# Largest deviation of h2: a maximum and a minimum of four sequences on VectorE in place of ScalarE's difference

## The chip, the cores and the metric

One Trainium2 chip, of which the kernel uses one core. The core has a matrix engine (TensorE, PE in the rows), a vector engine (VectorE, DVE), an activation engine (ScalarE, ACT), a general one (GpSimd, POOL) and a queue engine (SyncE, SP). Each runs its own list of instructions in order, and they wait for each other by semaphores. The metric is device time in microseconds (us); lower is better.

## The reference, cut to what matters

A language model layer on 64 sequences of 128 tokens, 256 features wide. A hash of neighbouring token numbers picks a row of an embedding table, a projection makes `h`, one attention block and one quantised feed-forward block follow:

```python
h = tok(x)                                   # gather, projection, scale
h = h + attn(layernorm(h))                   # 8 heads; this h is h2 in the kernel
h = h + ffn(layernorm(h))

def act_qdq(x):                              # first step of ffn
    scale = jnp.maximum(jnp.max(jnp.abs(x)) / 32767.0, 1e-12)
    return jnp.clip(jnp.round(x / scale), -32768.0, 32767.0) * scale
```

The first step of `ffn` needs one number of all tokens: the largest magnitude of the normalised `h2`. For one token that is the largest `|h2 - mean|` times the token's `1 / std`, and the kernel takes the maximum of these over all tokens.

## The kernel before, in words

The kernel has three blocks, with a barrier between them: `prepare` (constants, folded weights, hash), `attention`, and `feed_forward`. Attention takes its 64 sequences in 16 groups of four (`GS = 4`). A sequence is one slot of a software pipeline: `slot(g, s, par)` is written once for each engine, with `n = g * 4 + s` and `s` from 0 to 3, and each engine does in slot `n` what it owes to sequences `n`, `n - 1`, `n - 2` and so on. The groups 2 to 11 run in a loop of two groups, the others are written out; two more groups of slots behind the last one empty the pipeline. The order inside a slot is written by hand and is what the engines follow.

In one slot, TensorE makes the scores of sequence `n` (L605), turns the normalised values of `n - 2` (L613), turns the probabilities of `n - 1` (L624, which waits for `exped`), projects the output of `n - 2` (L633) and multiplies probabilities with values (L647) in two halves. Between these stand up to three front units, `front[0]`, `front[1]`, `front[2]`: small products for the next groups, with `front[2]` between the two halves of L647. In slots with `s = 0` there is no `front[0]`.

ScalarE, in the same slot: eight exponentials of sequence `n - 1` (L759), the high half of the turned output (L764), the copy of `front[0]`, the copy of the turned probabilities (L770, which waits for L624), the copies of `front[1]` and `front[2]` (L701 to L732), and as its last instruction the difference `dev = mean - h2` of sequence `n - 4` (L777).

VectorE, in the same slot: the residual sum `h2` of `n - 3` (L927), the reciprocal of the sums of `n - 2` (L932, which waits for L647), the normalised values `o_s` (L939, for which L613 waits), the statistics of `h2` (L942), bias added to the scores (L947), the low half of the turned output (L951, which waits for L764), the row maxima (L955), work for the next groups in slots 0 and 3, the maximum of `|dev|` of sequence `n - 5` (L969), the mean and variance (L974), and once per group two small copies into the tables `dev_max` (L977) and `mean_var` (L980). GpSimd makes `rstd` of `h2` from `mean_var` (L846, L848).

At the start of the third block `input_scale` multiplies `dev_max` by `rstd` (L1553), takes the maximum over the tokens (L1555), and makes from it the scale with which all products of the feed-forward block begin.

Of the kernel before, what the change touches and what calls it, by code (L numbers as in the profile page):

```python
# [5 lines left out]
ALU = mybir.AluOpType  # L6
ACT = mybir.ActivationFunctionType
F32 = mybir.dt.float32
# [5 lines left out]
AX_X = mybir.AxisListType.X  # L14
RMAX = bass.bass_isa.ReduceOp.max

P = 128
NSEQ = 64
GS = 4
# [4 lines left out]
DM = 256  # L24
# [33 lines left out]
def build(nc, x, emb, proj, scale, w_qk, w_v, w_out, b_out, conv, w_gate, w_up, w_down, out):  # L58

    with ExitStack() as keep:  # L60
        def sb(name, shape, dt):
            return keep.enter_context(nc.sbuf_tensor(name, shape, dt))


        t = {}
        t["ident32"] = sb("ident32", [P, P], F32)
        t["wup"] = sb("wup_hl", [P, 2, DT, FF], F16)
        t["wgate"] = sb("wgate_hl", [P, 2, DT, FF], F16)
        t["wdown"] = sb("wdown_hl", [P, 2, FT, DM], F16)
        t["big"] = sb("big", [P, NG * NCH * CW], I16)  # L70
        t["mean_var"] = sb("mean_var", [P, NSEQ, 2], F32)
        t["rstd"] = sb("rstd2", [P, NSEQ], F32)
        t["dev_max"] = sb("dev_max", [P, NSEQ], F32)
        h2 = t["big"][:, 0:NSEQ * DM * 2].bitcast(F32).rearrange("p (n f) -> p n f", f=DM)
        h2_d = nc.dram_tensor("h2_scratch", [P, NSEQ * DM], F32, kind="Internal").ap()
        h2_saved = keep.enter_context(nc.semaphore("h2_saved"))
        with ExitStack() as attn:
            def sba(name, shape, dt):
                return attn.enter_context(nc.sbuf_tensor(name, shape, dt))
            a = {}  # L80
            a["ident16"] = sba("ident16", [P, P], F16)
            a["rows"] = sba("rows", [P, NSEQ], U32)
            a["emb_rows"] = sba("emb_rows", [P, 2, GS, ED], F32)
            a["pt"] = sba("pt_hl", [P, 2, DM], F16)
            a["g"] = sba("g_hl", [P, 2, HP, P], F16)
            a["mv"] = sba("mv_hl", [P, 2, DM], F16)
            a["wo"] = sba("wo_hl", [P, 2, DT, DM], F16)
            a["bias"] = sba("pos_bias", [P, 2, HP, P], F32)
            a["bout"] = sba("bout_row", [P, DM], F32)
            a["h_scale"] = sba("h_scale", [P, 1], F32)  # L90
            a["x_scale"] = sba("x_scale", [P, 1], F32)
            a["minus_half"] = sba("minus_half", [P, GS], F32)
            a["eps"] = sba("eps", [P, GS], F32)

            W = FF * DM // P
            free = t["big"][:, NSEQ * DM * 2:]
            a["raw"] = [free[:, 2 * i * W:2 * (i + 1) * W].bitcast(F32) for i in range(3)]
            a["levels"] = free[:, 6 * W:7 * W]
            a["steps"] = sba("steps", [P, 3, FF * DM // P // WBLK], F32)
            a["inv_steps"] = sba("inv_steps", [P, 3, FF * DM // P // WBLK], F32)  # L100
            a["quant"] = attn.enter_context(nc.semaphore("quant"))
            prepare(nc, t, a, x, emb, proj, scale, w_qk, w_v, w_out, b_out, conv, w_gate, w_up, w_down)
            attention(nc, t, a, emb, h2, h2_d, h2_saved)
        feed_forward(nc, t, h2, h2_d, h2_saved, out)
# [267 lines left out]
def is_seq(n):  # L372

    return not isinstance(n, int) or 0 <= n < NSEQ


def wait(eng, sem, value):

    if not isinstance(value, int) or value > 0:
        eng.wait_ge(sem, value)  # L380


def attention(nc, t, a, emb, h2, h2_d, h2_saved):
# [5 lines left out]
    with ExitStack() as ctx:  # L389
        def sb(name, shape, dt):  # L390
            return ctx.enter_context(nc.sbuf_tensor(name, shape, dt))

        def sem(name):
            return ctx.enter_context(nc.semaphore(name))
# [20 lines left out]
        oT_hl = sb("oT_hl", [P, 2, 2, DT * P], F16)  # L415
        bn2 = sb("bn2", [P, GS, 6], F32)
        mv2 = sb("mv2", [P, GS, 2], F32)
        dev = sb("dev", [P, 2, DM], F32)
        dm4 = sb("dm4", [P, GS], F32)
        var2 = sb("var2", [P, GS], F32)  # L420
        row_numbers = sb("row_numbers", [P, 2, GS], U32)

# [27 lines left out]
        h2_done = sem("h2_done")  # L450
        stats2 = sem("stats2")
        aggr2 = sem("aggr2")
        dev_done = sem("dev_done")
        dev_maxed = sem("dev_maxed")
        mv_moved = sem("mv_moved")
        dev_moved = sem("dev_moved")
        rstd2_step = sem("rstd2_step")

        ffw_turned = sem("ffw_turned")
# [235 lines left out]
        def _(act):  # L695
# [56 lines left out]
            def slot(g, s, par):  # L752
                n = g * GS + s
                front = front_units(g, s, par)
                if is_seq(n - 1):
                    b = (s + 1) % 2
                    act.wait_ge(maxed, n)
                    for q in range(H):
                        last = act.activation(lg[:, b, q, :], lg[:, b, q, :], ACT.Exp, bias=row_max[:, b, q:q + 1])  # L759
                    last.then_inc(exped, 1)  # L760
                if is_seq(n - 2):
                    act.wait_ge(o_turned, n - 1)
                    wait(act, projected, n - 3)
                    act.mul(oT_hl[:, s % 2, 0, :], ps_y[:, 0:DM], SC_O).then_inc(o_high, 1)  # L764
                if front and front[0]:
                    front[0]()
                if is_seq(n - 1):
                    act.wait_ge(p_turned, n)
                    wait(act, mixed, n - 2)
                    act.copy(pT[:, b, :, :].rearrange("p (u q) j -> p u (q j)", u=2), ps_p[:, :, :]).then_inc(p_copied, 1)  # L770
                for unit_read in front[1:]:
                    unit_read()
                if is_seq(n - 4):

                    act.wait_ge(aggr2, n - 3)
                    wait(act, dev_maxed, n - 5)
                    act.activation(dev[:, s % 2, :], h2[:, n - 4, :], ACT.Identity, bias=mv2[:, s % GS, 0:1],  # L777
                                   scale=-1.0).then_inc(dev_done, 1)

            def front0():  # L780
                copy_raw(0)
# [94 lines left out]
        def _(dve):  # L876
# [42 lines left out]
            def slot(g, s, par):  # L919
                n = g * GS + s  # L920
# [42 lines left out]

                if is_seq(n - 3):
                    dve.wait_ge(stats2, n - 2)
                if is_seq(n - 5):

                    dve.wait_ge(dev_done, n - 4)
                    dve.tensor_reduce(dm4[:, (s + 3) % GS:(s + 3) % GS + 1], dev[:, (s + 1) % 2, :], AX_X, ALU.max,  # L969
                                      apply_absolute_value=True).then_inc(dev_maxed, 1)  # L970
                if s == 3 and is_seq(n + 2 * GS):
                    aggr_h(g + 2)
                if is_seq(n - 3):
                    dve.bn_aggr(mv2[:, m, :], bn2[:, m, :]).then_inc(aggr2, 1)  # L974
                if is_seq(n - 5) and s == 0:
                    dve.wait_ge(dev_maxed, n - 4)
                    dve.tensor_copy(t["dev_max"][:, bass.ts(g - 2, GS)], dm4[:, :]).then_inc(dev_moved, 1)  # L977
                if is_seq(n - 3) and s == 2:
                    dve.wait_ge(aggr2, n - 2)
                    dve.tensor_copy(t["mean_var"][:, bass.ts(g - 1, GS), :], mv2[:, :, :]).then_inc(mv_moved, 1)  # L980

            def front0():
                split_raw(0, 0)
# [552 lines left out]
def input_scale(nc, ctx, t, c, a_tok, turned, ident):  # L1536

    tok = ctx.enter_context(nc.sbuf_tensor("x_tok", [P, NSEQ], F32))
    mx = ctx.enter_context(nc.sbuf_tensor("x_mx", [P, 1], F32))
    gx = ctx.enter_context(nc.sbuf_tensor("x_gx", [P, 1], F32))
    step = ctx.enter_context(nc.semaphore("x_step"))
    spread = ctx.enter_context(nc.semaphore("x_spread"))
    rstd = t["rstd"]

    def pe_part(pe):
        pe.wait_ge(step, 2)
        pe.transpose(turned, mx[:, :].to_broadcast([P, P]), ident).then_inc(spread, 1)  # L1550

    def dve_part(dve):
        dve.tensor_tensor(tok[:, :], t["dev_max"][:, :], rstd[:, :], ALU.mult).then_inc(step, 1)  # L1553
        dve.wait_ge(step, 1)
        dve.tensor_reduce(mx[:, :], tok[:, :], AX_X, ALU.max).then_inc(step, 1)  # L1555
        dve.wait_ge(spread, 1)
        dve.tensor_reduce(gx[:, :], turned, AX_X, ALU.max).then_inc(step, 1)
        dve.wait_ge(step, 3)
        dve.tensor_scalar(c["s_x"], gx[:, :], 1.0 / QMAX, TINY, ALU.mult, ALU.max).then_inc(step, 1)
        dve.wait_ge(step, 4)  # L1560
        dve.reciprocal(c["k_x"], c["s_x"]).then_inc(step, 1)
        dve.wait_ge(step, 5)
        dve.tensor_scalar(a_tok[:, :], rstd[:, :], c["k_x"], None, ALU.mult).then_inc(step, 1)
        dve.wait_ge(step, 6)
    return pe_part, dve_part
# [100 lines left out]
```

## Time and profile before

| | us |
|---|---|
| median of three runs | 1084.72 (1081.08 to 1085.91) |
| the profiled execution, its time | 1083.38 |
| the profiled execution, its span (first to last instruction) | 1081.6 |
| busy in the span: PE, DVE, ACT, POOL | 945.6, 841.4, 702.3, 201.6 |

The span of the profiled execution splits, by the timeline, into the preparation and the first front units (to 61 us), the slots of attention (to 524 us) and the feed-forward block (from 529 us). Busy time counts instructions that run, not those that wait.

### The profile page before, as it was taken

How to read it: one execution, taken by the hardware profiler on the slowest of the kernel's cores; microseconds unless marked ns; L12 is line 12 of the kernel's file. 1: busy time of each engine (PE TensorE's matmuls, PEld its weight loads, DVE VectorE, ACT ScalarE, POOL GpSimd, SP SyncE). 2: the span in 40 equal slices, each digit the busy share in tenths (PEclk: the TensorE clock that was granted, in tenths of full speed). 3: DMA queues.
4: the chain of work that ended last, by engine and by line, in shares of the span. 5: the costliest groups of instructions: out<-in, count | busy, mean ns of one | idle time of the engine just before them, and what ended most of it. 6: DMA issues, size and time to landing. Idle time of an engine off the chain costs nothing.

```text
span 1081.6 us, 19908 instructions
## 1 busy us (share of the span) xinstructions
PE 945.6 (87%) x6628; PEld 645.8 (60%) x6628; DVE 841.4 (78%) x1329; ACT 702.3 (65%) x1131; POOL 201.6 (19%) x222
## 2 busy tenths in 40 slices
PE   4578888888888988888399999999988999589998
PEld 4367777777777777777244444444433444278887
DVE  4867777777777777776367776999978999978885
ACT  1467777777777777776033335888878999733432
POOL 4423333233332323100000000333320000000000
PEclk9699999999999999999599999999989999889999
DMA  6000000000000000000156667888855666656762
GB/s 225 6 6 26 26 26 25 24 24 24 13 15 22 23 25 25 21 21 21 39 184 246 227 244 250 292 288 281 278 194 185 204 191 201 235 207 224 240 235 78
DMA packets 62122, 138.50 MB, mean 128 GB/s; under 512 B 22209, under 2 KB 33793, under 8 KB 61953
## 3 DMA queue, kind: packets, MB, share of 16 engines
q1 hardware_dynamic: 59600, 135.64, 36.8%
q0 software_dynamic: 2048, 2.10, 1.0%
q8 instruction: 24, 0.39, 0.1%
q10 hardware_dynamic: 432, 0.22, 0.1%
q14 instruction: 18, 0.14, 0.0%
HBM read 65.59 MB, written 68.16 MB: 124 GB/s over the span
## 4 chain that ended last, share of the span: by engine, by line
PE 30%; DMA 7%; ACT 4%; DVE 3%; issue 3%; POOL 2%; SPq 1%; DVEq 0%; POOLq 0%; ACTq 0%
PE ps_c L1640 18%; PE ps_c L1294 12%; DMA work<-gate_scratch 6%; POOL work L1388 2%; ACT work L1347 1%; ACT work L1350 1%; DVE big L1426 1%; ACT wgate_hl L1353 1%; DMA work<-level_scratch 1%; SPq L1207 1%; DVE big L1451 0%; DVE xq_hl L1495 0%; DMA work<-work 0%; DMA level_scratch<-work 0%; DVE wgate_hl L1468 0%
## 5 line engine op out<-in xcount | busy, mean ns | idle before, releaser
L1640 PE MATMUL ps_c<-xq_hl,wup_hl 128*128 (+1 forms) x1152 | 257.1, 384 | 9.2 <-DVE amax L1421 4.6
L1640 PEld LDWEIGHTS ps_c<-xq_hl,wup_hl 128*128 128x128 f16 x1152 | 112.3, 99 | 153.1 <-DVE amax L1421 10.5
L759 ACT ACTIVATE lg<-lg,row_max 128x128 f32<-128x128 f32 x512 | 155.8, 390 | 0.2
L647 PEld LDWEIGHTS ps_o<-v_aug,pT 128*128 128x128 f32 x1024 | 127.8, 193 | 23.3 <-ACT pT L770 12.6
L647 PE MATMUL ps_o<-v_aug,pT 128*128 128x33 f32 x1024 | 132.4, 275 | 3.3 <-ACT pT L770 1.1
L1294 PE MATMUL ps_c<-wdown_hl,work 128*128 128x256 f16 x1152 | 127.4, 274 | 7.5 <-DVE work L1502 7.5
L1640 PE MATMUL ps_c<-xq_hl,wgate_hl 128*128 (+1 forms) x576 | 127.2, 385 | 7.0 <-DVE xq_hl L1406 7.0
L1294 PEld LDWEIGHTS ps_c<-wdown_hl,work 128*128 128x128 f16 x1152 | 113.4, 99 | 21.5 <-issue 7.8
L624 PE MATMUL ps_probs<-ident,lg 128*128 128x128 f32 x512 | 75.1, 293 | 50.3 <-ACT lg L759 50.3
L1316 ACT COPY big<-ps_c 128x1536 f32<-128x1536 f32 x32 | 46.1, 1440 | 96.6 <-PE ps_c L1640 96.6
L1640 PEld LDWEIGHTS ps_c<-xq_hl,wgate_hl 128*128 128x128 f16 x576 | 57.0, 99 | 77.0 <-DVE xq_hl L1406 7.3
L1360 ACT CAST work<-xq_hl 128x1536 f16<-128x1536 int16 x32 | 47.1, 1472 | 81.8 <-DVE xq_hl L1495 81.8
L624 PEld LDWEIGHTS ps_probs<-ident,lg 128*128 128x128 f32 x512 | 59.4, 149 | 68.0 <-ACT lg L759 67.9
L770 ACT COPY pT<-ps_probs 128x1024 f32<-128x1024 f32 x64 | 64.8, 1012 | 40.9 <-PE ps_probs L624 40.9
L1388 POOL TENSOR_SCALAR work<-work 128x1536 uint16<-128x1536 f32 x32 | 47.1, 1473 | 233.2 <-ACT work L1326 148.9
L947 DVE TENSOR_TENSOR lg<-ps_scores,pos_bias 128x1024 f32<-128x1024 f32 x64 | 78.2, 1223 | 5.3 <-PE ps_scores L605 2.8
L955 DVE TENSOR_REDUCE row_max<-lg 128x8 f32<-128x1024 f32 x64 | 77.4, 1209 | 0.1
L605 PE MATMUL ps_scores<-xT,qT 64*128 64x128 f32 x1024 | 75.5, 288 | 1.4 <-DVE wdown_hl L1013 1.4
L1414 DVE TENSOR_REDUCE amax<-big 128x1536 f32 (+1 forms) x32 | 56.1, 1752 | 22.4 <-ACT big L1316 22.1
L932 DVE RECIPROCAL inv_sum<-ps_o 128x8 f32<-128x8 f32 x64 | 13.2, 206 | 69.7 <-PE ps_o L647 69.0
L605 PEld LDWEIGHTS ps_scores<-xT,qT 64*128 64x128 f32 x1024 | 63.1, 190 | 4.8 <-DVE wdown_hl L1013 1.6
L1433 DVE CUSTOM_DVE_ANT_0 wgate_hl<-wgate_hl,work,acc_p 128x1536 int16<-128x1536 int16 x31 | 56.4, 1818 | 6.6 <-POOL work L1388 6.4
(189 smaller groups left out, 1535.7 us busy)
## 6 DMA issues: line engine op xcount, KB each, us to landing
gate_scratch<-big SPq DMA_DIRECT2D x32, 768.0 KB, 3.3
work<-gate_scratch SPq DMA_DIRECT2D x32, 768.0 KB, 4.4
level_scratch<-work SPq DMA_DIRECT2D x32, 384.0 KB, 2.6
work<-level_scratch SPq DMA_DIRECT2D x32, 384.0 KB, 3.4
qu_scratch<-work SPq DMA_DIRECT2D x32, 384.0 KB, 2.5
xq_hl<-qu_scratch SPq DMA_DIRECT2D x16, 768.0 KB, 5.6
h_scratch<-big SPq DMA_DIRECT2D x16, 512.0 KB, 2.6
xq_hl<-h_scratch SPq DMA_DIRECT2D x16, 512.0 KB, 6.4
```

The source lines that it names most:

```text
L605: last = pe.matmul(ps_s[:, parity, pair * P:(pair + 1) * P], qT[r, par, pair, s * P:(s + 1) * P], xT[r, par, s * P:(s + 1) * P], start=Tru ...
L624: last = pe.transpose(ps_p[:, q // HP, q % HP * P:(q % HP + 1) * P], lg[:, b, q, :], t["ident32"][:, :])
L647: last = pe.matmul(ps_o[:, h * (DV + 1):(h + 1) * (DV + 1)], pT[:, b, q, :], v_aug[:, par if s else 1 - par, (s - 1) % GS, h, :], start=Tr ...
L759: last = act.activation(lg[:, b, q, :], lg[:, b, q, :], ACT.Exp, bias=row_max[:, b, q:q + 1])
L770: act.copy(pT[:, b, :, :].rearrange("p (u q) j -> p u (q j)", u=2), ps_p[:, :, :]).then_inc(p_copied, 1)
L947: dve.tensor_tensor(lg[:, b, :, :].rearrange("p (u q) j -> p u (q j)", u=2), ps_s[:, :, :], a["bias"][:, :, :, :].rearrange("p u q j -> p ...
L955: dve.tensor_reduce(row_max[:, b, :], lg[:, b, :, :], AX_X, ALU.max, negate=True).then_inc(maxed, 1)
L1294: last = pe.matmul(ps_c[b % 2][:, s // 2, s % 2 * DM:(s % 2 + 1) * DM], o_hl[:, b % 2, xh, k * GT + s * P:k * GT + (s + 1) * P], t["wdown" ...
L1388: pool.tensor_scalar(lv[:, ch, :], sig, 65536.0, 1.0, ALU.mult, ALU.mult).then_inc(levelled, 1)
L1414: dve.tensor_reduce(amax[:, bass.ts(m, 1)], staged[:, b * NCH + ch, :], AX_X, ALU.max, apply_absolute_value=True).then_inc(g_maxed, 1)
L1433: dve.tensor_tensor_reduce(mag[:, ch, :], mag[:, ch, :], lv[:, ch, :], 1.0, 0.0 if first(m) else acc_p[:, 1 - ch:2 - ch], ALU.mult, ALU.ma ...
L1640: last = pe.matmul(ps[:, f, :], w[:, wh, k, cols], xq[:, xh, k, tok], start=i == 0, stop=i == len(terms) - 1)
```

## The change

ScalarE's difference `dev`, the maximum of its magnitude, and the copy of it leave the slots. In their place VectorE reduces `h2` itself, four sequences in one instruction: the maximum at the end of the slot with `s = 2` of the following group, the minimum at the end of the slot with `s = 1` of the group after that. `input_scale` then takes the larger of (maximum - mean) and (mean - minimum) of each token, with three more small operations on 128x64. A wait for the statistics, which stood ahead of the removed maximum, gets an empty semaphore step of its own.

```diff
-        t["dev_max"] = sb("dev_max", [P, NSEQ], F32)
+        t["h_top"] = sb("h_top", [P, NSEQ], F32)
+        t["h_bottom"] = sb("h_bottom", [P, NSEQ], F32)
...
-        dev = sb("dev", [P, 2, DM], F32)
-        dm4 = sb("dm4", [P, GS], F32)
...
-                if is_seq(n - 4):
-
-                    act.wait_ge(aggr2, n - 3)
-                    wait(act, dev_maxed, n - 5)
-                    act.activation(dev[:, s % 2, :], h2[:, n - 4, :], ACT.Identity, bias=mv2[:, s % GS, 0:1],
-                                   scale=-1.0).then_inc(dev_done, 1)
...
                 if is_seq(n - 3):
                     dve.wait_ge(stats2, n - 2)
-                if is_seq(n - 5):
-
-                    dve.wait_ge(dev_done, n - 4)
-                    dve.tensor_reduce(dm4[:, (s + 3) % GS:(s + 3) % GS + 1], dev[:, (s + 1) % 2, :], AX_X, ALU.max,
-                                      apply_absolute_value=True).then_inc(dev_maxed, 1)
+                    dve.sem_inc(stats_wait, 1)
                 if s == 3 and is_seq(n + 2 * GS):
                     aggr_h(g + 2)
                 if is_seq(n - 3):
                     dve.bn_aggr(mv2[:, m, :], bn2[:, m, :]).then_inc(aggr2, 1)
-                if is_seq(n - 5) and s == 0:
-                    dve.wait_ge(dev_maxed, n - 4)
-                    dve.tensor_copy(t["dev_max"][:, bass.ts(g - 2, GS)], dm4[:, :]).then_inc(dev_moved, 1)
                 if is_seq(n - 3) and s == 2:
                     dve.wait_ge(aggr2, n - 2)
                     dve.tensor_copy(t["mean_var"][:, bass.ts(g - 1, GS), :], mv2[:, :, :]).then_inc(mv_moved, 1)
+                    dve.tensor_reduce(t["h_top"][:, bass.ts(g - 1, GS)], h2[:, bass.ts(g - 1, GS), :], AX_X,
+                                      ALU.max).then_inc(topped, 1)
+                if s == 1 and is_seq((g - 2) * GS):
+                    dve.tensor_reduce(t["h_bottom"][:, bass.ts(g - 2, GS)], h2[:, bass.ts(g - 2, GS), :], AX_X,
+                                      ALU.min).then_inc(bottomed, 1)
...
     def dve_part(dve):
-        dve.tensor_tensor(tok[:, :], t["dev_max"][:, :], rstd[:, :], ALU.mult).then_inc(step, 1)
+        mean = t["mean_var"][:, :, 0]
+        dve.tensor_tensor(tok[:, :], t["h_top"][:, :], mean, ALU.subtract).then_inc(near, 1)
+        dve.tensor_tensor(below[:, :], mean, t["h_bottom"][:, :], ALU.subtract).then_inc(near, 1)
+        dve.wait_ge(near, 2)
+        dve.tensor_tensor(tok[:, :], tok[:, :], below[:, :], ALU.max).then_inc(near, 1)
+        dve.wait_ge(near, 3)
+        dve.tensor_tensor(tok[:, :], tok[:, :], rstd[:, :], ALU.mult).then_inc(step, 1)
```

## Rows read from the trace of the kernel before

**Rows 1.** The page: busy us of each engine, share of the span, instructions.
```profile
PE 945.6 (87%) x6628; PEld 645.8 (60%) x6628; DVE 841.4 (78%) x1329; ACT 702.3 (65%) x1131; POOL 201.6 (19%) x222
```

**Rows 2.** Waits of TensorE, 89 to 495 us: us in total, times, longest.
```profile
PE ps_probs L624 <- ACT lg L759: 48.2, 56, 1.2
```

**Rows 3.** Timeline of ScalarE: start, us, instruction; slots without and with `dev`.
```profile
75.56 2.43 ACT L759 ACTIVATE lg<-lg,row_max 128x128 f32<-128x128 f32 x8
...
82.28 2.44 ACT L759 ACTIVATE lg<-lg,row_max 128x128 f32<-128x128 f32 x8
...
103.46 2.43 ACT L759 ACTIVATE lg<-lg,row_max 128x128 f32<-128x128 f32 x8
...
110.18 0.50 ACT L777 ACTIVATE dev<-big,mv 128x256 f32<-128x256 f32 x1
110.58 2.44 ACT L759 ACTIVATE lg<-lg,row_max 128x128 f32<-128x128 f32 x8
```

**Rows 4.** Timeline, all engines, one slot (s = 2); in brackets the wait ahead.
```profile
213.63 1.09 PE L624 MATMUL ps_probs<-ident,lg 128*128 128x128 f32 x8 [0.65 <-ACT lg L759]
...
216.74 0.60 PE L567 MATMUL ps_front<-xT_hl,g_hl 128*128 128x512 f16 x2
...
217.38 0.60 ACT L725 ACTIVATE qT<-ps_front 128x512 f32<-128x512 f32 x1 [1.01 <-PE ps_front L567]
...
220.76 1.09 PE L624 MATMUL ps_probs<-ident,lg 128*128 128x128 f32 x8 [0.71 <-ACT lg L759]
```

**Rows 5.** Groups of ScalarE's instructions, 89 to 495 us: count, busy us, mean ns.
```profile
L777 ACT ACTIVATE dev<-big,mv 128x256 f32 (+1 forms) x57 | 28.6, 502 | 0.0
```

**Rows 6.** Timeline of TensorE, line 624, from s = 0 to s = 1, twice.
```profile
113.07 1.09 PE L624 MATMUL ps_probs<-ident,lg 128*128 128x128 f32 x8 [1.12 <-ACT lg L759]
120.27 1.09 PE L624 MATMUL ps_probs<-ident,lg 128*128 128x128 f32 x8 [0.92 <-ACT lg L759]
...
198.20 1.97 PE L624 MATMUL ps_probs<-ident,lg 128*128 128x128 f32 x8 [1.12 <-ACT lg L759]
...
206.70 1.09 PE L624 MATMUL ps_probs<-ident,lg 128*128 128x128 f32 x8 [0.92 <-ACT lg L759]
```

**Rows 7.** Stretches: PE, PEld, DVE, ACT, POOL busy, granted clock, DMA share, GB/s.
```profile
199.00:200.00 1.00, 1.00 (x7) 0.94 (x6) 1.00 (x2) 0.00 (x0) 0.13 (x1) 0.50 0.00 0
```

**Rows 8.** Timeline of VectorE, from s = 1 to the start of s = 3.
```profile
208.42 0.41 DVE L969 TENSOR_REDUCE dm<-dev 128x1 f32<-128x256 f32 x1
208.75 0.17 DVE L974 BATCH_NORM_AGGREGATE mv<-bn 128x2 f32<-128x6 f32 x1
...
211.12 0.21 DVE L932 RECIPROCAL inv_sum<-ps_o 128x8 f32<-128x8 f32 x1 [1.67 <-PE ps_o L647]
...
213.88 0.42 DVE L951 SCALAR_TENSOR_TENSOR oT_hl<-ps_y,oT_hl 128x256 f16<-128x256 f32 x1 [0.43 <-ACT oT_hl L764]
214.22 1.21 DVE L955 TENSOR_REDUCE row_max<-lg 128x8 f32<-128x1024 f32 x1
215.35 0.41 DVE L969 TENSOR_REDUCE dm<-dev 128x1 f32<-128x256 f32 x1
...
218.19 0.21 DVE L932 RECIPROCAL inv_sum<-ps_o 128x8 f32<-128x8 f32 x1 [1.56 <-PE ps_o L647]
```

**Rows 9.** Lines 977 and 1432 by themselves: count, ns min/median/max, first and last start.
```profile
L977 DVE COPY dev_max<-dm x16: 169/170/172, 117.4 to 523.9; 128x4 f32 x10, 128x4 f32<-128x4 f32 x6
...
L1432 DVEq EVENT_SEMAPHORE  x32: 49/50/50, 674.9 to 805.0; - x32
```

**Rows 10.** Timeline, end of attention and start of the feed-forward block.
```profile
522.71 0.17 DVE L974 BATCH_NORM_AGGREGATE mv<-bn 128x2 f32<-128x6 f32 x1
...
523.45 1.01 POOL L848 TENSOR_TENSOR rstd<-var,minus_half 128x4 f32<-128x4 f32 x1
...
529.39 0.23 DVE L1553 TENSOR_TENSOR x_tok<-dev_max,rstd 128x64 f32<-128x64 f32 x1 [5.31 <-PEq L389]
529.65 0.22 DVE L1555 TENSOR_REDUCE x_mx<-x_tok 128x1 f32<-128x64 f32 x1
```

More of the change, by code:

```diff
@@ L452, in attention @@
         aggr2 = sem("aggr2")
-        dev_done = sem("dev_done")
-        dev_maxed = sem("dev_maxed")
+        stats_wait = sem("stats_wait")
+        topped = sem("topped")
+        bottomed = sem("bottomed")
         mv_moved = sem("mv_moved")
-        dev_moved = sem("dev_moved")
         rstd2_step = sem("rstd2_step")
@@ L1541, in input_scale @@
     tok = ctx.enter_context(nc.sbuf_tensor("x_tok", [P, NSEQ], F32))
+    below = ctx.enter_context(nc.sbuf_tensor("x_below", [P, NSEQ], F32))
+    near = ctx.enter_context(nc.semaphore("x_near"))
     mx = ctx.enter_context(nc.sbuf_tensor("x_mx", [P, 1], F32))
```

## The prediction, made before the result was known

> **What bounds the kernel now.** I read the page first. TensorE is the busiest engine over the span, VectorE next, ScalarE third at 65% [rows 1]. By these shares alone the change takes work from an engine with room and gives it to one with less. Shares are averages, so I went to the waits inside the stretch that the change touches, the slots of attention. There TensorE has one wait that matters: in 56 slots it stands ahead of L624 until ScalarE's exponentials are done, 48.2 us in sum [rows 2]. So TensorE, though busy, doesn't set the pace here. The reader should see that an engine at 65% does.
>
> The timeline of one slot shows the ring that closes once per slot [rows 4]. TensorE turns the probabilities (L624), ScalarE copies them, TensorE does the first half of L647 and then `front[2]` (here L567, which ends at 217.34), ScalarE copies that (217.38, after a wait of 1.01 for it), does `dev`, does eight exponentials, and only then can TensorE start L624 again (220.76). ScalarE waits inside this ring only for TensorE's pieces of it, and TensorE only for ScalarE. From one L624 to the next it is 7.13 us. `dev` sits in the ring, directly ahead of the exponentials, which need nothing of it: it is in the way only because ScalarE runs in order.
>
> **What `dev` costs in the ring.** It starts at 110.18 and the exponentials at 110.58, so it pushes them back by 0.40 us [rows 3], less than its 502 ns [rows 5] since the next instruction starts before it has ended. The trace holds its own experiment: the first four slots have no `dev` yet. There the exponentials of s = 3 and the next s = 0 start at 75.56 and 82.28, 6.72 apart; the same two places one group later, with `dev`, at 103.46 and 110.58, 7.12 apart [rows 3]. Both readings give 0.40 us. 57 differences stand ahead of exponentials between 89 and 495 us [rows 5]; behind that, in the last three slots, TensorE no longer waits for ScalarE, and I count nothing. 57 x 0.40 = 22.8 us.
>
> Does anything else end later once 0.40 is gone? TensorE's waits ahead of L624 are 1.12 (s = 0), 0.92 (s = 1), 0.65 (s = 2) and 0.71 (s = 3) [rows 4, 6]. All exceed 0.40, so 0.25 to 0.72 remain and TensorE does not become the bound. VectorE's L951 waits 0.43 for ScalarE's L764 [rows 8], which comes right behind the exponentials and moves with them: that wait shrinks to 0.03. VectorE is then nearly level with the ring, but not on it, and what follows has more room, as worked out next. I take the full 0.40; the lower bound of 0.35 allows VectorE to be 0.05 late in each slot.
>
> **What the reductions cost.** No row shows a reduction of 128x4x256 of `h2`. The nearest is L955: also 1024 floats of a partition, also to a few maxima, 1.21 us, with the next instruction 1.13 behind its start (214.22 to 215.35) [rows 8]. The other bound is four times the 0.41 of the removed maximum over 256 [rows 8], 1.64, if every sequence paid its own start. I take 1.13 of VectorE's time for each, since elements and type are those of L955. What is given back is 0.33 in every slot for L969 (208.42 to 208.75) [rows 8].
>
> The minimum goes to the end of s = 1, ahead of a wait of 1.67 of L932 for TensorE; the maximum to the end of s = 2, ahead of a wait of 1.56 [rows 8]. Left over: 1.67 + 0.33 - 1.13 = 0.87 and 1.56 + 0.33 - 1.13 = 0.76. These waits end with L647, which hangs on the same L624 that VectorE's L951 follows, so the faster ring leaves them as they are. With 1.64 the rest is still 0.36 and 0.25. Cost 0: they hide in VectorE's waits for TensorE. Without that cover they would cost 32 x 1.13 = 36 us. L927, queued behind each reduction, comes 0.8 later, but its reader L613 also waits for `o_s`, which comes later still. Slots 0 and 3 receive nothing and lose 0.33, and once a group the copy to `dev_max` of 0.17 [rows 9].
>
> The empty semaphore step, 64 times: a like step on VectorE's queue takes 50 ns [rows 9]. Bounds 0 and 3.2 us; it stands ahead of the same waits, so I take 0.
>
> **What comes back at the clock.** In five slots with s = 0, of 14, L624 takes 1.97 us and not 1.09. The first is at 198.20, the others at 256.25, 314.30, 372.33 and 430.29. The granted clock behind the wait is 0.50, the 1.2 GHz level [rows 7]; before the fall TensorE stood idle for 1.12 us. From there to the L624 of s = 1 it takes 8.50 us and not 7.20 [rows 6]: 1.30 each, 6.5 in all. The waits of 0.92 in s = 1, 0.71 and 0.65 were never followed by such a fall. With 0.40 less, the longest wait is about 0.72, below all that were followed by one. I therefore expect none of the five. Bounds: 0 and 6.5 us gained; I take 6.5, since every wait that would remain is of the harmless size.
>
> **The ends.** Before, the last work ahead of the barrier is GpSimd's L848, 523.45 + 1.01 = 524.46, and VectorE starts again at 529.39 [rows 10]. After, L974 comes 0.33 earlier, at 522.38, then the copy of the means, then both last reductions with nothing left to hide them: 522.76 + 1.13 + 1.21 = 525.1, 0.6 later. Bounds 0 (the barrier hides it) and 1.6 (reductions of 1.64 each). `input_scale` gets three more operations, two of them side by side; a step there is 0.26 (529.39 to 529.65) [rows 10]: between 0.52 and 0.78, I take 0.7. The feed-forward block is otherwise untouched.
>
> **The sum.** 1083.38 - 22.8 - 6.5 + 0.6 + 0.7 = 1055.4 us for an execution like the profiled one. The median of the runs is 1.34 above that execution, so 1056.7.
>
> **The rivals.**
>
> 1. *The clock still falls.* The chain gains 22.8, but the falls stay, all or some: with all five 1083.4 - 21.5 = 1061.9, as a median 1063.2. For it: only five of 14 waits of 1.12 led to a fall, so more than that wait decides, and the new rhythm may meet it elsewhere. Against: some 40 shorter waits, none with a fall, and none in the four slots without `dev`.
>
> 2. *VectorE sets the pace; slower.* VectorE's added work counts in full: 2 x 1.21 - 4 x 0.41 - 0.17 = 0.61 a group, 16 groups 9.8, with the ends 1083.4 + 9.8 + 1.3 = 1094.5. For it: 78% against 65% busy [rows 1], and L951 with 0.03 left. Against: the 0.87 and 0.76 left over. The place is s = 1 and s = 2, where an overrun delays `o_s`, L613 and, once the 0.25 or 0.31 left ahead of L624 are used up, the ring. It starts to cost when a reduction holds VectorE for 1.13 + 0.87 + 0.25 = 2.25 us, and makes the kernel slower when two overruns eat the 1.6 a group saves, at about 3.0 us each: 2.5 times L955. The Trainium skill (Perfetto Trace Analysis, "Optimizing Scalar/DVE Operations") speaks for this rival: it advises handing work to ScalarE when VectorE is the saturated one, and the change does the reverse; by that rule the 1094.5 would stand. The trace does not bear it out in this stretch, as VectorE waits 1.56 and 1.67 us there.
>
> 3. *Part of the gain is taken back.* Reductions near 2.3 us, or L951 late by more than 0.05 in each slot: half of 22.8 remains, and 1083.4 - 11.4 + 1.3 = 1073.3, up to 6.5 less with the clock.
>
> 4. *No gain.* Some other wait of 0.40 takes `dev`'s place ahead of the exponentials: 1083.4 + 1.3 = 1084.7. The four slots without `dev` speak against it, though VectorE did less in them.
>
> **How the numbers follow.** My forecast has 0.62, the first rival 0.25, the third 0.06, the fourth 0.03, the second 0.04. The predicted time is the forecast's, 1056.7. The range runs from 1051.5 (1056.7 less the 3.6 by which the lowest run shown lies under the median, less the 1.3 of the ends) to 1066 (the first rival's 1063.2 and 57 x 0.05 = 2.9 more), which holds the first two cases. About 0.5% is what a measurement of this kernel can tell from no change: faster 0.93, same 0.03, slower 0.04.
>
> **What would show it.** Right: ScalarE's exponentials follow the copy of `front[2]` directly and start 6.7 us apart; TensorE's waits ahead of L624 are 0.25 to 0.75; L624 has no 1.97 left and the granted clock no 0.50 between 90 and 490 us; the reductions take 1.2 us, with L932 behind them still waiting for L647. Wrong: an L932 that starts right behind L927 in s = 2 and s = 3, a wait of L613 for `o_s`, or exponentials waiting for the row maxima would show VectorE as the new bound; L624 of 1.97 us would show the falls still there.

## The result, and the profile after

The changed kernel takes 1054.76 us (median of four runs, 1050.81 to 1058.57); the kernel before, on the same chip, 1082.90. The ratio is 0.9737, 95% interval 0.9701 to 0.9772. The profiled execution of the changed kernel took 1050.81 us, with a span of 1049.0. Line numbers have moved: L623 answers to L624 of before, L758 to L759, L925 to L932, L944 to L951, L948 to L955.

The page, busy us of each engine, answers to [rows 1]. The span is 3% shorter, VectorE has more to do and ScalarE less.

```profile
PE 934.5 (89%) x6628; PEld 638.0 (61%) x6628; DVE 853.9 (81%) x1284; ACT 676.5 (64%) x1067; POOL 201.9 (19%) x222
```

The waits of TensorE in the slots, 84 to 461 us (us in total, times, longest), answer to [rows 2]. There are as many waits for the exponentials as before, but each is shorter by 0.40: 25.9 us in place of 48.2.

```profile
PE ps_probs L623 <- ACT lg L758: 25.9, 56, 0.7
```

ScalarE's timeline behind `front[2]`, at s = 1 and s = 2, against [rows 3]. The copy of `front[2]` is followed by the exponentials at once, 0.49 us behind its start, and they start 6.73 us apart.

```profile
201.29 0.59 ACT L700 COPY eT_hl<-ps_front 128x512 f16<-128x512 f16 x1 [0.91 <-PE ps_front L527]
201.78 2.44 ACT L758 ACTIVATE lg<-lg,row_max 128x128 f32<-128x128 f32 x8
...
208.01 0.60 ACT L724 ACTIVATE qT<-ps_front 128x512 f32<-128x512 f32 x1 [1.01 <-PE ps_front L566]
208.51 2.43 ACT L758 ACTIVATE lg<-lg,row_max 128x128 f32<-128x128 f32 x8
```

TensorE's L623, one group from s = 3 on, against [rows 4, 6]. The waits are 0.32, 0.72, 0.52 and 0.26. No L623 between 84 and 465 us takes 1.97 us.

```profile
210.99 1.09 PE L623 MATMUL ps_probs<-ident,lg 128*128 128x128 f32 x8 [0.32 <-ACT lg L758]
217.72 1.09 PE L623 MATMUL ps_probs<-ident,lg 128*128 128x128 f32 x8 [0.72 <-ACT lg L758]
224.52 1.09 PE L623 MATMUL ps_probs<-ident,lg 128*128 128x128 f32 x8 [0.52 <-ACT lg L758]
231.06 1.09 PE L623 MATMUL ps_probs<-ident,lg 128*128 128x128 f32 x8 [0.26 <-ACT lg L758]
```

One L623 behind them is slow, in the last three slots, where TensorE no longer waits for the exponentials. It answers to a slow L624 of before at 500.03.

```profile
469.84 1.92 PE L623 MATMUL ps_probs<-ident,lg 128*128 128x128 f32 x8
```

Its stretch, columns as in [rows 7], has the clock at the 1.2 GHz level:

```profile
470.00:471.00 1.00, 1.00 (x7) 1.00 (x6) 1.00 (x3) 0.38 (x1) 0.00 (x0) 0.50 0.01 4
```

VectorE from s = 1 to s = 3, against [rows 8]. Both reductions take 1.2 us, and the L925 behind each still waits for TensorE, 1.09 and 0.85 us. L944 has no wait left: ScalarE's L763 ends at 204.48, and VectorE's L940 at the same time.

```profile
199.54 1.19 DVE L970 TENSOR_REDUCE h_bottom<-big  x1
...
202.16 0.21 DVE L925 RECIPROCAL inv_sum<-ps_o 128x8 f32<-128x8 f32 x1 [1.09 <-PE ps_o L646]
...
203.26 1.22 DVE L940 TENSOR_TENSOR lg<-ps_scores,pos_bias 128x1024 f32<-128x1024 f32 x1
...
204.12 0.36 ACT L763 ACTIVATE oT_hl<-ps_y 128x256 f16<-128x256 f32 x1
...
204.52 0.43 DVE L944 SCALAR_TENSOR_TENSOR oT_hl<-ps_y,oT_hl 128x256 f16<-128x256 f32 x1
...
206.43 1.22 DVE L967 TENSOR_REDUCE h_top<-big  x1
...
208.82 0.21 DVE L925 RECIPROCAL inv_sum<-ps_o 128x8 f32<-128x8 f32 x1 [0.85 <-PE ps_o L646]
```

The end of attention, against [rows 10]. VectorE ends at 493.11, GpSimd's L841 at 492.23.

```profile
491.22 1.01 POOL L841 TENSOR_TENSOR rstd<-var,minus_half 128x4 f32<-128x4 f32 x1
491.90 1.21 DVE L970 TENSOR_REDUCE h_bottom<-big 128x4 f32<-128x1024 f32 x1
497.17 0.23 DVE L1547 TENSOR_TENSOR x_tok<-h_top,mean_var 128x64 f32<-128x64 f32 x1 [4.06 <-PEq L390]
...
498.09 0.22 DVE L1554 TENSOR_REDUCE x_mx<-x_tok 128x1 f32<-128x64 f32 x1
```

Where the 32.6 us between the two spans went, by the start of L624 or L623 in the fourth slot that has one (84.77, 83.90) and in the last slot with a wait (493.91, 464.12), and by the start of the feed-forward block (529.39, 497.17): up to the fourth slot 0.9, in the 57 slots 28.9, from there to the feed-forward block 2.4, in that block 0.4.

### The profile page after: what moved, and what is told of

It is laid out like the page before. It is cut to its first block, busy times and chain, and to the rows that moved or that the text cites. A ratio compares the mean times of both kernels' runs of the same rounds, so it can differ in the third digit from the quotient of the medians.

```text
span 1049.0 us, 19714 instructions
## 1 busy us (share of the span) xinstructions
PE 934.5 (89%) x6628; PEld 638.0 (61%) x6628; DVE 853.9 (81%) x1284; ACT 676.5 (64%) x1067; POOL 201.9 (19%) x222
## 4 chain that ended last, share of the span: by engine, by line
PE 30%; DMA 7%; ACT 4%; DVE 4%; issue 3%; POOL 2%; SPq 1%; DVEq 0%; POOLq 0%; ACTq 0%
PE ps_c L1639 18%; PE ps_c L1285 12%; DMA work<-gate_scratch 6%; POOL work L1379 2%; ACT work L1338 1%; ACT work L1341 1%; DVE big L1417 1%; ACT wgate_hl L1344 1%; DMA work<-level_scratch 1%; SPq L1198 1%; DVE big L1442 0%; DVE xq_hl L1486 0%; DMA work<-work 0%; DMA level_scratch<-work 0%; DVE wgate_hl L1424 0%
## 5 line engine op out<-in xcount | busy, mean ns | idle before, releaser
L758 ACT ACTIVATE lg<-lg,row_max 128x128 f32<-128x128 f32 x512 | 156.0, 390 | 0.6 <-DVE row_max L948 0.5
L646 PEld LDWEIGHTS ps_o<-v_aug,pT 128*128 128x128 f32 x1024 | 126.1, 191 | 25.0 <-ACT pT L769 14.3
L646 PE MATMUL ps_o<-v_aug,pT 128*128 128x33 f32 x1024 | 131.3, 274 | 3.4 <-ACT pT L769 0.8
L623 PE MATMUL ps_probs<-ident,lg 128*128 128x128 f32 x512 | 70.6, 281 | 27.8 <-ACT lg L758 27.8
L623 PEld LDWEIGHTS ps_probs<-ident,lg 128*128 128x128 f32 x512 | 55.9, 142 | 45.5 <-ACT lg L758 45.5
L940 DVE TENSOR_TENSOR lg<-ps_scores,pos_bias 128x1024 f32<-128x1024 f32 x64 | 78.4, 1225 | 5.5 <-PE ps_scores L604 2.6
L948 DVE TENSOR_REDUCE row_max<-lg 128x8 f32<-128x1024 f32 x64 | 77.4, 1209 | 0.1
L825 POOL DMA_INDIRECT emb_rows<-in_L_tok_emb_weight,row_numbers x56 | 56.3, 1005 | 24.8 <-issue 14.0
```

The lines of the kernel that those rows point to most:

```text
L623: last = pe.transpose(ps_p[:, q // HP, q % HP * P:(q % HP + 1) * P], lg[:, b, q, :], t["ident32"][:, :])
L646: last = pe.matmul(ps_o[:, h * (DV + 1):(h + 1) * (DV + 1)], pT[:, b, q, :], v_aug[:, par if s else 1 - par, (s - 1) % GS, h, :], start=Tr ...
L825: pool.indirect_dma_start(a["emb_rows"][:, par, s, :], None, emb, bass.IndirectOffsetOnAxis(ap=row_numbers[:, par, s:s + 1], axis=0)).then ...
L940: dve.tensor_tensor(lg[:, b, :, :].rearrange("p (u q) j -> p u (q j)", u=2), ps_s[:, :, :], a["bias"][:, :, :, :].rearrange("p u q j -> p ...
L948: dve.tensor_reduce(row_max[:, b, :], lg[:, b, :, :], AX_X, ALU.max, negate=True).then_inc(maxed, 1)
```

## The experiments

Each was timed against the kernel before on its own chip, where that took 1083.24 us (e1 to e4), 1083.65 (e5 to e8) and 1084.18 (e9 to e12); ratios are to that, with 95% intervals.

**e1: the changed kernel again.** No edit.

> The changed kernel once more, to compare with the three below on one chip and to see whether its profile repeats. Theory (ScalarE's difference stood in the ring): periods of 6.72 us between the exponentials, no multiplication of 1.97 us in L623 between 90 and 460 us, about 1055 us. If the clock's falls are a matter of chance, one to five of them show in this profile, at 1.3 us each.

Measured 1053.35 us, ratio 0.9725 (0.9701 to 0.9749). The 57 slots take 380.2 us again, as after, and none of their L623 is slow. The ring's numbers repeat. The very first L623, ahead of those slots, does take 1.97 us, behind a wait of 0.69; that of after, behind 0.58, took 1.09.

**e2: the difference stays, in another place.**

```diff
-                for unit_read in front[1:]:
+                for unit_read in front[1:2]:
                     unit_read()
                 if is_seq(n - 4):
                     ...
                     act.activation(dev[:, s % 2, :], h2[:, n - 4, :], ACT.Identity, ...
+                for unit_read in front[2:]:
+                    unit_read()
```

> The kernel before, with ScalarE's difference moved one step forward in its slot, ahead of the copy of front[2], where ScalarE waits 0.91 to 1.10 us for TensorE. All of VectorE's old work stays. Theory (the gain is the place of the difference in the ring): the full gain of 22.8 + 6.5 us without the cost of the ends, about 1053 to 1054 us. Rival (the gain comes from VectorE's own work, the maxima and copies that left): no gain, about 1083 us. Rival (ScalarE's total work counts): no gain either.

Measured 1053.05 us, ratio 0.9719 (0.9698 to 0.9740): the full gain, with all of ScalarE's and VectorE's old work still done. ScalarE's timeline of e2 shows how: `dev` now runs while ScalarE waits for TensorE's `front[2]`; the wait for that falls from 1.01 to 0.61, and the copy ends no later.

```profile
102.02 0.51 ACT L776 ACTIVATE dev<-big,mv 128x256 f32<-128x256 f32 x1
103.14 0.60 ACT L725 ACTIVATE qT<-ps_front 128x512 f32<-128x512 f32 x1 [0.61 <-PE ps_front L567]
103.64 2.43 ACT L759 ACTIVATE lg<-lg,row_max 128x128 f32<-128x128 f32 x8
```

Both rivals fall: neither VectorE's lighter slots nor ScalarE's smaller sum of work made the gain. The place did.

**e3, e9, e4: the reductions shorter, twice, three times.** e3 reduces 8 of 256 features, so its scale is that of 8 features.

```diff
-   ... h2[:, bass.ts(g - 1, GS), :], AX_X, ALU.max)
+   ... h2[:, bass.ts(g - 1, GS), 0:8], AX_X, ALU.max)          # e3, and so for the minimum
...
+   dve.tensor_reduce(t["h_top1"][...], h2[...], AX_X, ALU.max)  # e9; e4 has one more; and so for the minimum
```

> The changed kernel, with both reductions cut to 8 of the 256 features (so the scale is that of 8 features). Theory (the reductions hide in VectorE's waits for TensorE): the slots keep their 6.72 us, only the two last reductions and the end get shorter, by about 2 us: 1052 to 1053 us. Rival (VectorE is level with the ring and its work counts): up to 32 x 1.05 = 33 us faster, about 1021 us.

> The changed kernel with each reduction made twice (one into an unused tile). Theory (the cover is what L925 and L623 still wait): 1.13 us more against 1.09 and 0.85 of VectorE and 0.25 and 0.32 of TensorE is just covered; the slots keep 6.72 us, the end costs up to 1.4 us: 1053 to 1056 us. Rival (VectorE's work counts in proportion, as a third of what three times cost): about 1070 us, half of the way to the kernel with three.

> The changed kernel with each reduction made three times (two of them into unused tiles). Theory (waits of 1.09 and 0.85 us of VectorE and 0.25 and 0.32 us of TensorE are the cover): 2.26 us more at s = 1 and s = 2 overrun by 0.92 and 1.09, so 2.0 us a group, 30 us over 15 groups, and 4.5 us at the end: about 1089 us, slower than before. Rival (all of VectorE's work counts): 32 x 2.26 = 72 us, about 1127 us. Rival (VectorE has far more room): only the end, about 1059 us.

Measured: e3 1054.46 us, ratio 0.9744 (0.9716 to 0.9772); e9 1057.92, 0.9750 (0.9715 to 0.9784); e4 1086.27, 1.0014 (0.9994 to 1.0035). In e3 the 57 slots take 380.3 us, as with full reductions: these cost the slots nothing. Nor does the end get shorter: GpSimd's L841 ends at 493.75 and VectorE starts again at 498.69, 4.94 later, just as after (492.23 to 497.17) and before (524.46 to 529.39). The last two reductions lie beside that time. The ends of e9 and e4 show how much fits beside it (lines of GpSimd and VectorE, first e9, then e4):

```profile
493.96 1.01 POOL L843 TENSOR_TENSOR rstd<-var,minus_half 128x4 f32<-128x4 f32 x1
...
496.90 1.21 DVE L976 TENSOR_REDUCE h_bottom<-big 128x4 f32<-128x1024 f32 x1
...
499.91 0.23 DVE L1553 TENSOR_TENSOR x_tok<-h_top,mean_var 128x64 f32<-128x64 f32 x1 [1.80 <-PEq L392]
```

```profile
523.85 1.01 POOL L845 TENSOR_TENSOR rstd<-var,minus_half 128x4 f32<-128x4 f32 x1
...
529.04 1.21 DVE L982 TENSOR_REDUCE h_bottom<-big 128x4 f32<-128x1024 f32 x1
...
530.57 0.22 DVE L1559 TENSOR_TENSOR x_tok<-h_top,mean_var 128x64 f32<-128x64 f32 x1 [0.33 <-PEq L394]
```

In e9 VectorE ends 3.14 us behind GpSimd, and the block still starts 4.94 behind GpSimd. In e4 VectorE ends 5.39 behind GpSimd, and the block starts 0.32 behind VectorE.

In e9 VectorE's part of the cover is used up, as its timeline shows: the L927 (L932 of before) behind the doubled reductions has no wait left in front. TensorE's part is nearly whole (its waits ahead of L625 at s = 2 and s = 3 are 0.25 and 0.28 to 0.32), and the 57 slots still take 380.3 us. The time is 1.9 us above what was expected and, by the ratios, 3 above e1, which is within the intervals; its profile has more than that in the feed-forward block, 557.3 us against 550.9 in e1, where nothing was changed. In the other profiles that block takes 549.4 to 555.0. Why was not followed up.

```profile
202.49 1.21 DVE L976 TENSOR_REDUCE h_bottom<-big  x1
204.00 0.21 DVE L927 RECIPROCAL inv_sum<-ps_o 128x8 f32<-128x8 f32 x1
```

In e4 the cover is gone, and TensorE waits for `o_s` as in the second rival of the prediction. TensorE's waits, 90 to 460 us:

```profile
PE ps_y L616 <- DVE o_s L936: 27.7, 26, 1.5
PE ps_probs L627 <- ACT lg L762: 15.9, 27, 0.7
```

TensorE now waits for VectorE in two slots of four. From s = 1 it takes 6.97 us in place of 6.53, from s = 2 mostly 7.54 to 7.76 in place of 6.72; 0.92 and 1.09 more had been expected, and why the first is only 0.44 was not followed up. Between two and three reductions (2.2 to 3.3 us of VectorE per site) cost begins. At three the kernel is back at the time of before, but only in part through the ring. Of the 32.9 us over e1 the 57 slots have 23.4, with four falls of the clock behind waits of 0.98 to 1.49 for `o_s`, 1.4 to 1.6 us each where it can be read; 8.2 lie between those slots and the feed-forward block, with two slow L627 where e1 has one.

**e5: the kernel before again.** No edit.

> The kernel before, profiled a second time, to see whether the clock's falls repeat. Theory (the wait of 1.12 us ahead of s = 0's L624 lets the clock fall): again two to seven multiplications of about 1.97 us in L624, all of them with s = 0, none behind the waits of 0.92, 0.71 and 0.65; about 1083 us. Rival (the five falls belonged to that one execution): none, or at other places.

Measured 1082.17 us over ten runs, 1075.09 to 1087.17; ratio 0.9995 (0.9967 to 1.0022). The profiled execution, 1077.05 us, has one slow L624 in the 57 slots, not five, again at s = 0 behind a wait of 1.14:

```profile
454.72 1.97 PE L624 MATMUL ps_probs<-ident,lg 128*128 128x128 f32 x8 [1.14 <-ACT lg L759]
463.20 1.09 PE L624 MATMUL ps_probs<-ident,lg 128*128 128x128 f32 x8 [0.92 <-ACT lg L759]
```

Without its 1.35 us (8.48 to the next L624, not 7.13) the 57 slots take 402.6 us (404.0 less 1.35), and so do those of the first profile (409.1 less 6.5). The two executions of one kernel differ by the number of falls, which is neither none nor a constant.

**e6: the ring lengthened, the rest as changed.**

```diff
+                if is_seq(n - 4):
+                    act.wait_ge(h2_done, n - 3)
+                    act.mul(dev[:, s, :], h2[:, n - 4, :], -1.0)
```

> The changed kernel with an instruction of the old difference's size put back into ScalarE's old place, at the end of each slot; nobody reads its output, and VectorE does what it does in the changed kernel. Theory (the place in the ring is the whole of the gain): 57 x 0.40 = 22.8 us come back, and the waits of 1.12 us with up to 6.5 us of falls: 1076 to 1083 us. Rival (VectorE's part brought the gain): about 1054 us.

Measured 1072.55 us, ratio 0.9931 (0.9898 to 0.9964), below what was expected, and for a reason in the rows: the filler pushes the exponentials back by 0.30 us (200.11 to 200.41), not 0.40.

```profile
200.11 0.41 ACT L775 ACTIVATE dev<-big 128x256 f32 x1
200.41 2.43 ACT L759 ACTIVATE lg<-lg,row_max 128x128 f32<-128x128 f32 x8
```

The slots lengthen by just that, from 6.72 to 7.03, and 57 x 0.30 = 17.1 us on 1053.35 make 1070.5. No L624 of its 57 slots is slow, though each of the 14 with s = 0 waits 1.02 to 1.08 us, like this one:

```profile
195.79 1.09 PE L624 MATMUL ps_probs<-ident,lg 128*128 128x128 f32 x8 [1.03 <-ACT lg L759]
```

**e7 and e8: the wait of s = 0 alone.** e7 puts the filler of e6 into the slots with s = 3 of the changed kernel; e8 moves the difference as in e2, in the slots with s = 3 of the kernel before.

```diff
+                if is_seq(n - 4) and s == 3:             # e7
...
+                cut = 2 if s == 3 else len(front)        # e8: difference between front[:cut] and front[cut:]
```

> The same filler in the slots with s = 3 alone, ahead of the exponentials of s = 0, so that only the wait ahead of s = 0's L623 is 1.12 us again. The ring gives 15 x 0.40 = 6.0 us. Theory (that wait lets the clock fall): some of its multiplications take 1.97 us again, 1.3 us each: 1060 to 1066 us. Rival (falls need the whole old rhythm): none, 1059 us.

> The kernel before, with ScalarE's difference moved ahead of the copy of front[2] in the slots with s = 3 alone, so that the wait ahead of s = 0's L624 alone falls to 0.72. The ring gives 14 x 0.40 = 5.6 us. Theory (the falls hang on that wait): no multiplication of 1.97 us is left, 6.5 us more, about 1071 us. Rival (the falls hang on the whole rhythm, or on chance): they stay, about 1077 us.

Measured: e7 1059.30 us, 0.9803 (0.9772 to 0.9834); e8 1070.08, 0.9877 (0.9848 to 0.9907). In e7 the wait is 1.02 to 1.05 (the filler is the shorter one) and 2 of 14 L624 at s = 0 are slow, at 112.5 and 276.3, 1.3 us each. The time is below the 1060 to 1066 expected, near the rival's 1059, because the ring gives 0.30 a group and not 0.40: 14 x 0.30 and two falls are 6.8 us on 1053.35, or 1060.2. It is the slow L624 that speak for the falls here, not the time. The stretches of e7 (PE, PEld, DVE, ACT, POOL busy, granted clock, DMA share, GB/s) show the clock there: at its full 2.4 GHz level while TensorE waits, at the 1.2 GHz level behind it, full again from 116 us on.

```profile
111.00:112.00 1.00, 0.43 (x4) 0.19 (x2) 0.93 (x2) 1.00 (x4) 1.00 (x1) 1.00 0.00 0
112.00:113.00 1.00, 0.55 (x3) 0.55 (x4) 0.63 (x2) 0.67 (x3) 1.00 (x1) 0.78 0.00 0
113.00:114.00 1.00, 1.00 (x7) 1.00 (x6) 1.00 (x2) 0.00 (x0) 0.13 (x1) 0.50 0.03 8
...
116.00:117.00 1.00, 1.00 (x12) 0.98 (x11) 0.81 (x3) 0.00 (x0) 0.34 (x1) 1.00 0.00 0
```

In e8 no L624 of the 57 slots is slow, though the waits of 0.92 at s = 1 are all still there; s = 0 and s = 1 of one group:

```profile
196.35 1.09 PE L624 MATMUL ps_probs<-ident,lg 128*128 128x128 f32 x8 [0.72 <-ACT lg L759]
...
203.56 1.09 PE L624 MATMUL ps_probs<-ident,lg 128*128 128x128 f32 x8 [0.92 <-ACT lg L759]
```

It gained 13.6 us on the kernel before of its chip (10.1 to 16.5 by the interval), of which the ring gives 14 x 0.40 = 5.6; 8.0 are left (4.5 to 10.9) and the falls of the first profile are worth 6.5. One profile without a fall would show little, as that of e5 has only one; the whole runs gain more than the ring gives. So in this rhythm the falls go with the one long wait per group. Which of the long waits has one stays open.

**e10, e11, e12: one more piece out of the ring.** The rows above point to it: TensorE still waits 1.8 us a group (0.32 + 0.72 + 0.52 + 0.26), and ScalarE about 1 us in every slot for `front[2]`, which TensorE does behind half of L646. The edit does `front[2]` first, on the changed kernel (e10), on that of e2 (e11) and on the kernel before (e12).

```diff
+                    if front[2]:
+                        front[2]()
                     pe.wait_ge(p_copied, n)
                     wait(pe, o_normed, n - 1)
                     for q in range(H):
-                        if q == H // 2 and front[2]:
-
-                            front[2]()
```

> The changed kernel with one more piece of the ring taken away: TensorE does front[2] ahead of the whole of L646, not between its halves, so that ScalarE's copy of it, and with it the exponentials, need not wait for the first half. Theory (the ring through ScalarE still sets the pace): the waits ahead of L623 (1.8 us a group) and those of TensorE for the copied probabilities shrink until TensorE or VectorE is full; VectorE is busy for about 23.4 of 26.8 us a group, so a group takes 24.0 to 25.5 us, 1018 to 1037 us in all. Rival (TensorE or VectorE is at its limit already): 1053 us or slower.

> The same move of front[2] on the kernel with ScalarE's difference in the gap (VectorE keeps its old, lighter work; no reduction over four sequences). Theory: the ring grows by 0.40 against the run before, VectorE's work falls by some 0.8 us a group; if VectorE is the next bound this is faster than the run before by up to 10 us, if the ring still is, slower by up to 20 us.

> The same move of front[2] on the kernel before, with ScalarE's difference in its old place. Theory (the difference costs 0.40 us only while the ring sets the pace): with the ring shortened by about 0.8 us the difference costs little, and this is within 5 us of the run before it. Rival (the difference costs its 22.8 us in any order): 20 us or more slower than that run.

Measured: e10 1011.50 us, ratio 0.9336 (0.9307 to 0.9365); e11 1021.24, 0.9418 (0.9377 to 0.9458); e12 1020.63, 0.9422 (0.9390 to 0.9454). e10 is faster than it was expected to be, and the fastest of all. TensorE is busy for 307.89 of 310 us in its slots, and nothing is left of its waits for the exponentials; its stretch from 90 to 400 us:

```profile
90.00:400.00 310.00, 307.89 (x2981) 277.15 (x2979) 286.58 (x624) 273.65 (x667) 115.07 (x137) 1.00 0.08 28
```

With TensorE as the bound, the place of the difference on ScalarE no longer matters: e12 is within 5 us of e11, as expected, and TensorE waits for ScalarE's exponentials for 0.7 us in all in e12 and not at all in e11. Yet both are 9 to 10 us behind e10. The expectation for e11 was that it is slower than e10 only if the ring still sets the pace, and faster if VectorE does; it is slower, though not through the ring. The waits of TensorE from 90 to 400 us point to VectorE, first e10, then e12 (e11 has 9.3 us of the same wait):

```profile
PE ps_y L612 <- DVE o_s L931: 1.1, 4, 0.3
```

```profile
PE ps_y L613 <- DVE o_s L938: 8.3, 16, 0.7
PE ps_probs L624 <- ACT lg L758: 0.7, 3, 0.3
```

In e12 VectorE, at the end of s = 0, still has the maximum of `|dev|` and the copy to `dev_max` ahead of L931, and TensorE waits for `o_s`:

```profile
161.04 0.41 DVE L968 TENSOR_REDUCE dm<-dev 128x1 f32<-128x256 f32 x1
...
161.61 0.17 DVE L976 COPY dev_max<-dm 128x4 f32 x1
...
162.87 0.44 PE L613 MATMUL ps_y<-ident,o_s 128*128 128x128 f32 x2 [0.73 <-DVE o_s L938]
```

The change takes both out of that slot and puts its reductions where VectorE waits. No run moved these two alone, so this cause is read from the waits and not shown by an experiment. Two of ten such waits of e11 (0.68 to 0.75 us), 0.73 and 0.74 us long, were followed by a fall of the clock; the first, on TensorE's timeline of e11:

```profile
213.11 0.63 PE L613 MATMUL ps_y<-ident,o_s 128*128 128x128 f32 x2 [0.73 <-DVE o_s L939]
...
213.95 1.92 PE L624 MATMUL ps_probs<-ident,lg 128*128 128x128 f32 x8
```

So the length of a wait alone does not decide on a fall.

The new place of VectorE's work was worth nothing while the ring set the pace (e2 equals e1), and goes with some 9 us once it does not.

## Why the prediction was right, step by step

*The ring.* Right in mechanism and nearly in size. 0.40 us for each of 57 differences was 22.8; without the falls of the clock the 57 slots took 402.6 us before and 380.2 after, 22.4 less, which is 0.40 in each of the 56 slots in which TensorE waits for the exponentials. In the one slot where it does not, 5.48 us long before and after, there was nothing to gain. e2 and e6 show that it is the place: the same instruction in a gap costs nothing, another one back in the ring costs what it delays the exponentials.

*Nothing else ends later.* Right, and at L951 as narrow as said: its 0.03 became 0. The 0.87 and 0.76 of L932 are 1.09 and 0.85. e3, e9 and e4 put the edge between two and three reductions per site (2.2 and 3.3 us), and the working's 2.25 lies in there. That two overruns would eat the ring's whole 1.6 a group at about 3.0 us is not borne out: at 3.3 us they cost 1.2 to 1.4 a group, and e4 comes level with the kernel before only with its falls of the clock and its longer end.

*The clock.* The five falls went as forecast, and their 6.5 us are right against the execution from which they were read. The reason given, that a wait of about 0.72 is short enough, holds in the 57 slots but not as a rule. In the changed kernel itself the clock falls ahead of 469.84, behind waits of 0.74 and 0.49, so the prediction's own sign of being right, no slow L624 between 90 and 490 us, came out against it there; it had not looked at the same fall of before, at 500.03. And e11 has falls behind 0.73 and 0.74 in another order of TensorE's work. Also e5 shows that another execution of the kernel before had one fall. A term read from one profile was here partly that execution's own: read from e5 it would have been 1.35. That the first profile lay 1.34 us from the median of its runs was luck; e8, over whole runs, puts the term at 4.5 to 10.9 us.

*The ends.* The step that missed, in size: 0.6 was put down for the last two reductions, and they cost nothing, its lower bound. The working took the end of the last engine as what the start of the next block follows. But in 13 of the 14 profiles that start is 4.93 or 4.94 us behind GpSimd's end, though VectorE worked until 0.88 us behind it after the change and until 3.14 in e9; only in e4, at 5.39, did VectorE's end decide. What takes GpSimd's end so long to be followed stays open. The three more operations cost 0.66 (498.09 - 497.17 less the 0.26 of before), against 0.7. Not foreseen were 2.0 us between the last turned probabilities and the feed-forward block (17.87 to 15.84). In the first profile the clock was low there once more, 0.50 from 513 to 518 us while TensorE multiplied, where after it was 1.00 from 482 to 486. In e5 the stretch took 16.68, and in e2, which has the old work at the end and the full clock up to 488 us, 16.05. So about 1.8 of it is again one execution's and not the change's.

*The sum.* For an execution like the profiled one it gave 1055.4, and 1050.81 came: the 57 slots gave 28.9 of the 29.3 put down, and 0.9 ahead of them, 2.4 behind them and 0.4 in the last block were gained, where the ends had been put at a cost of 1.3. The median, 1054.76 against 1056.7, came nearer. The lower end of the range, by its own working, is 1051.8 and not 1051.5.

*The rivals.* The first (falls remain) did not come in the slots that it meant: none in the 57 slots of the five profiles with only short waits (after, e1, e2, e3, e9). In the last three slots one remained in all five. The second, by which VectorE's added work counts in full, did not come for the change as it is, and e4 shows VectorE holding TensorE up at three reductions. The third and fourth fell with the 22.4 us of the ring. The advice in the Trainium skill (Perfetto Trace Analysis, "Optimizing Scalar/DVE Operations") to hand work to ScalarE when VectorE is saturated did not apply: VectorE was 81% busy over the span after the change, and still waited at the two places where the work was put.

## What to carry to other kernels

Look for the ring that closes once per iteration, and for instructions that stand in it only by the order of their engine: moving such an instruction into the same engine's wait brought as much as removing it (e2, e1). An engine's share of busy time says neither whether its work counts nor whether added work will; the wait behind the place does, and doubling the work there measures how much room it has. When one ring has been shortened, look which piece is next: here a changed order on TensorE brought another 42 us.

## What the runs showed of the hardware that was not expected

Runs of one kernel without any change spread over 12 us (1075.09 to 1087.17). In the two profiles of that kernel the clock fell to its 1.2 GHz level five times and once in the 57 slots, 1.3 to 1.4 us each, each time behind an idle TensorE of 1.12 or 1.14 us, of which each profile has 14 at s = 0 (1.11 to 1.15). Of 14 waits of 1.02 to 1.05 at s = 0 two were followed by a fall in e7, of 14 of 1.02 to 1.08 none in e6. The shorter waits of the kernel before (0.92, 0.71, 0.65) had none in those slots, yet two of ten waits of 0.68 to 0.75 had one in e11, where TensorE has no longer wait from 90 to 400 us. So the number of falls is no constant of a kernel, and a shorter wait is not a sure way around them.

In 13 of the 14 profiles the feed-forward block starts 4.93 or 4.94 us behind GpSimd's end, whatever VectorE does up to 3.14 us behind it.

Two ScalarE instructions of one shape, 128x256 floats, delay the next one differently: 0.40 us for the difference with a bias read per partition (0.50 us by itself), 0.30 us for the filler with a constant scale (0.41 us by itself). That the bias makes the difference was not tested.
